# Layer 0 query weights in 128 + 64 rows, key units around layer 1's query projection, the norm root ahead of the key rests, expert halves released one by one

**Trace summary.** One profiled execution on the slowest core, in us unless ns is written; L12 is line 12 of the kernel. 1 busy time (PEld: TensorE's weight loads), 2 busy tenths in 40 slices (PEclk: granted clock), 3 DMA queues, 4 the chain that ended last, 5 costly groups with the idle time before them and its releaser, 6 DMA issues.

```text
span 1358.7 us, 28116 instructions
## 1 busy us (share of the span) xinstructions
PE 1240.2 (91%) x12607; PEld 942.9 (69%) x12607; DVE 759.4 (56%) x581; ACT 572.3 (42%) x808; POOL 363.6 (27%) x215
## 2 busy tenths in 40 slices
PE   4999899999979999999999999897999999697875
PEld 4786698787756666767777777675877878484411
DVE  1632779897425776663333333545998989543311
ACT  0220555874314444444333433255777778102100
POOL 5320215542415556663432433300000000000000
PEclk9999999999989999999999999998999999798999
DMA  9677644444323333343224223177767565275897
GB/s 268 242 279 309 230 132 140 134 137 147 114 104 110 138 125 124 125 147 132 94 110 161 102 94 134 53 302 277 267 241 260 204 218 190 76 297 186 317 409 305
DMA packets 56406, 252.54 MB, mean 186 GB/s; under 512 B 6736, under 2 KB 8400, under 8 KB 37920
## 3 DMA queue, kind: packets, MB, share of 16 engines
q1 hardware_dynamic: 49232, 236.80, 47.6%
q10 hardware_dynamic: 6048, 11.01, 2.4%
q0 software_dynamic: 1008, 2.95, 0.6%
HBM read 199.10 MB, written 51.64 MB: 185 GB/s over the span
## 4 chain that ended last, share of the span: by engine, by line
PE 71%; DVE 11%; issue 6%; DMA 6%; SPq 4%; ACT 1%; POOL 0%; DVEq 0%; POOLq 0%
PE pk L876 18%; PE pk L623 9%; PE pk L886 9%; PE pk L900 6%; PE pk L929 6%; PE pk L917 5%; DVE big L1736 4%; PE pk L600 3%; PE pk L592 3%; PE pk L912 2%; DMA big<-in_wv 2%; DVE big L1713 2%; SPq L449 2%; PE pk L833 2%; PE pk L579 1%
## 5 line engine op out<-in xcount | busy, mean ns | idle before, releaser
L1713 DVE TENSOR_REDUCE big<-pk 128x4 f32<-128x2048 f32 (+1 forms) x100 | 224.9, 2249 | 247.4 <-PE pk L900 247.2
L1736 DVE TENSOR_TENSOR big<-big 128x2048 f32<-128x2048 f32 x97 | 222.4, 2292 | 35.3 <-ACT big L1342 17.0
L1160 ACT ACTIVATE big<-pk 128x512 f32<-128x512 f32 (+4 forms) x137 | 81.7, 610 | 360.0 <-PE pk L623 125.2
L1323 ACT ACTIVATE big<-pk,cols 128x512 f32<-128x512 f32 (+1 forms) x100 | 68.1, 681 | 209.6 <-PE pk L876 209.6
L553 POOL TENSOR_TENSOR key_l<-big,key_h 128x512 fp32r<-128x512 f32 (+1 forms) x100 | 125.1, 1274 | 85.2 <-ACT key_h L1160 85.2
L523 POOL TENSOR_TENSOR fill_l<-big,fill_h 128x512 fp32r<-128x512 f32 x56 | 95.4, 1707 | 157.3 <-ACT fill_h L1160 157.3
L1342 ACT ACTIVATE big<-pk 128x1536 f32<-128x1536 f32 (+2 forms) x98 | 123.8, 1263 | 0.0
L929 PE MATMUL pk<-big 128*32 128x128 f32 x3136 | 110.5, 278 | 12.4 <-issue 11.1
L506 POOL TENSOR_TENSOR rstd<-var,mhalf 128x1 f32<-128x1 f32 x9 | 5.0, 551 | 421.9 <-DVE var L1754 307.5
L917 PEld LDWEIGHTS pk<-big 32*128 32x128 f32 x3136 | 107.9, 188 | 12.4 <-issue 8.6
L917 PE MATMUL pk<-big 32*128 32x128 f32 x3136 | 109.5, 272 | 6.8 <-issue 6.8
(11 more groups left out here) (321 smaller groups left out, 2286.6 us busy)
## 6 DMA issues: line engine op xcount, KB each, us to landing
big<-in_moe SPq DMA_DIRECT2D x96, 512.0 KB, 14.4
big<-in_ctxT SPq DMA_DIRECT2D x24, 1024.0 KB, 6.9
k_spill<-big SPq DMA_DIRECT2D x24, 1024.0 KB, 4.8
big<-k_spill SPq DMA_DIRECT2D x24, 1024.0 KB, 5.0
big<-v_spill SPq DMA_DIRECT2D x24, 1024.0 KB, 5.4
v_spill<-big SPq DMA_DIRECT2D x10, 1024.0 KB, 4.8
v_spill<-big SPq DMA_DIRECT2D x36, 256.0 KB, 3.3
big<-in_ctxT SPq DMA_DIRECT2D x34, 256.0 KB, 3.0
```

Source lines behind the costliest of these rows:

```text
L1160: return nc.scalar.activation(dst, src, ACT.Copy)
L1713: V.tensor_reduce(peak[:, b, 4 * g:4 * g + 4], pk[:, 0:4, 0:KEYS[b]], AX, ALU.max).then_inc(max_done, 1)
L1736: V.tensor_tensor(p_sum, p_sum, p_T[T % 2], ALU.add).then_inc(added, 1)
```

**Starting point.**

| | before |
|---|---|
| time, median of 3 (lowest to highest), us | 1364.69 (1362.29 to 1368.45) |
| the profiled execution: time, span, us | 1360.49, 1358.7 |
| TensorE, VectorE, ScalarE, GpSimd busy | 91%, 56%, 42%, 27% |
| TensorE in the chain that ended last | 71% |
| first loads: issue to landing of dq (384 KB), uq (1536 KB), qr (1536 KB), uk (1024 KB), wv (1024 KB), us | 8.1, 14.5, 21.4, 24.6, 32.1 |
| first loads: issued at, in the same order, us | 2.59, 3.06, 3.53, 4.00, 8.14 |
| granted clock, 378 to 390.5, 390.5 to 396.5, 396.5 to 405.5, 405.5 to 409 us | 1.00, 0.71, 0.62, 1.00 |
| ScalarE's copies of the first key units of layer 1 start at, us | 381.93, 384.65, 387.37 |
| variance of layer 1's first norm, its root on GpSimd, start us | 379.79, 392.73 |
| key units of block 1 start at, us | 405.5 (0.9 behind the projection) |
| DMA engines' busy share, 1260 to 1290 and 1290 to 1320 us | 0.78 (304 GB/s), 1.03 (409 GB/s) |

**Reference program.**

```python
x = x + L0_xattn(layernorm(x), ctx)   # latent queries of width 192, 9 context rows a token, rope
x = x + L0_attn(layernorm(x))         # attention, then a Mamba block
x = x + L0_ffn(layernorm(x))          # ternary weights
x = x + L1_xattn(layernorm(x), ctx)   # int8-like fake quantization, all 12544 context tokens
x = x + L1_attn(layernorm(x))
x = x + L1_ffn(layernorm(x))          # 32 experts, 4 a token, and a shared one

# in L0_xattn
q_c = q @ W_dq                                        # 512 -> 192
q_nope = (q_c @ W_uq)                                 # 192 -> 16 heads x 128
q_rope = rope(q_c @ W_qr)                             # 192 -> 16 heads x 64
# in L1_xattn
q = qdq(x) @ qdq(wq).T + bq
k, v = split(cond @ wkv.T + bkv)
out = qdq(softmax(q @ k.T / sqrt(Dh)) @ v) @ qdq(wp).T + bp
# in L1_ffn, for the experts
Y = (silu(Xp @ W_gate) * (Xp @ W_up)) @ W_down
```

**Patch.** The layer 0 query weights of width 192 were held in two chunks of 96 rows; now a chunk of 128 and one of 64. The 64-row chunks of both weights stand in one tile (`qb`), rows 0 to 63 for the plain part and 64 to 127 for the rotated part, and the latent's second chunk is computed twice, once for each half of the partitions. The latent projection waits for the `dq` load alone. In layer 1, three key units of block 0 no longer wait for x, two key units of block 1 stand around the query projection, and two score groups follow them. GpSimd takes the norm root after the rests of context block 1. In the expert loop the first halves of the gate and up weights are loaded again after half of the group's matmuls, and groups that free nothing no longer wait.

```diff
--- before.py
+++ after.py
@@ -57,7 +57,7 @@
 NEG = 1.0e30
 
 
-L0X_W = dict(dq=0, uq=768, qr=4864, uk=8960, kr=11008, kvc=11136, uv=11648, wo=13696)
+L0X_W = dict(dq=0, uq=1024, qb=3072, qr=5120, uk=8960, kr=11008, kvc=11136, uv=11648, wo=13696)
 L0X_T = dict(g=21888, gT=26496, g2=31104, qn=32256, qr=34304, qa=36352,
              kcT=768, kcb=8320, kr=1920, krT=3072, krm=4864, vm=6016, vneg=7168,
              kb=26496, s=32256, pT=21888, ocT=23936, ohT=28288)
@@ -224,7 +224,7 @@
         gathered = sem("gathered")
         gathered2 = sem("gathered2")
         loads = {n: sem("ld_" + n) for n in (
-            "x cst seg l0x_a l0x_b l0x_c l0x_d l0x_o cols rows0 wv l0a_a l0a_b l0a_c l0a_d l0a_o w1 w2 w3 l1x_wq l1x_wp l1x_k "
+            "x cst seg l0x_q l0x_a l0x_r l0x_b l0x_c l0x_d l0x_o cols rows0 wv l0a_a l0a_b l0a_c l0a_d l0a_o w1 w2 w3 l1x_wq l1x_wp l1x_k "
             "ctx0 ctx1 l1a_q l1a_k l1a_o router shared shared_d").split()}
         gate_up_in = [[sem(f"ld_gate_up_{part}{s}") for s in range(SLOTS)] for part in "ab"]
         down_in = [sem(f"ld_down{s}") for s in range(SLOTS)]
@@ -290,6 +290,7 @@
         first_t = [4 * b for b in range(BLOCKS)]
 
         gu_done = sem("gate_up_done")
+        gu_half = sem("gate_up_first_half_done")
         eg_done = sem("expert_exp_done")
         h_done = sem("expert_h_done")
         hT_done = sem("expert_h_turned")
@@ -318,9 +319,10 @@
             sp.dma_start(seg_i[:, 0:1], A["seg"].rearrange("a t -> t a")).then_inc(L["seg"], 16)
             sp.dma_start(seg_i[:, 1:1 + P], A["seg"].broadcast_to([P, P])).then_inc(L["seg"], 16)
             w = L0X_W
-            load(R(w["dq"], 768), "dq", "l0x_a")
-            load(R(w["uq"], 4096, rows=96), "uq", "l0x_a")
-            load(R(w["qr"], 4096, rows=96), "qr", "l0x_b")
+            load(R(w["dq"], 1024), "dq", "l0x_q")
+            load(R(w["uq"], 2048), "uq", "l0x_a")
+            load(R(w["qb"], 2048), "qb", "l0x_a")
+            load(R(w["qr"], 2048), "qr", "l0x_r")
             load(R(w["uk"], 2048), "uk", "l0x_b")
             load(R(w["kr"], 128), "kr", "l0x_c")
             load(R(w["kvc"], 512), "kvc", "l0x_c")
@@ -478,16 +480,18 @@
                 load_expert(e)
             for q in range(GROUPS):
                 freed = [e for e in range(PER * q + SLOTS, PER * q + SLOTS + PER) if e < NE]
-                if freed:
-                    sp.wait_ge(gu_done, q + 1)
-                for part in range(2):
-                    for e in freed:
-                        load_gate_up(e, part)
+                if not freed:
+                    continue
+                sp.wait_ge(gu_half, q + 1)
+                for e in freed:
+                    load_gate_up(e, 0)
+                sp.wait_ge(gu_done, q + 1)
+                for e in freed:
+                    load_gate_up(e, 1)
                 if q == 0:
                     sp.wait_ge(*pe_s["su6"])
                     load_expert(12)
-                if freed:
-                    sp.wait_ge(dn_done, q + 1)
+                sp.wait_ge(dn_done, q + 1)
                 for e in freed:
                     load_down(e)
             sp.wait_ge(*dve_s["x6"])
@@ -556,12 +560,12 @@
             for b in range(BLOCKS):
                 if b == 1:
                     pool.wait_ge(wk_split, 1)
-                if b == 2:
-                    inverse_root(4, 4)
                 nt = TILES[b]
                 pool.wait_ge(ctx_upper, b + 1)
                 nc.gpsimd.tensor_tensor(ctx_l[b % 2][:, 0:nt], ctx_raw[b % 2][:, 0:nt],
                                         ctx_h[b % 2][:, 0:nt].bitcast(F32), ALU.subtract).then_inc(ctx_split, 1)
+                if b == 1:
+                    inverse_root(4, 4)
                 if b >= 1:
                     key_low_parts(b - 1)
             key_low_parts(BLOCKS - 1)
@@ -629,29 +633,35 @@
             w, t = L0X_W, L0X_T
             pe.wait_ge(L["cst"], 16)
             turn_x(0, 0)
-            pe.wait_ge(L["l0x_a"], 32)
+            pe.wait_ge(L["l0x_q"], 16)
             pe.wait_ge(*dve_s["xT0"])
-            wdq = R(w["dq"], KC, 192)
+            wdq = R(w["dq"], KC, 2 * P)
             for h in range(2):
                 for c in range(KC):
-                    m = mm(pk[0:96, 1, h * P:(h + 1) * P], wdq[:, c, h * 96:(h + 1) * 96], xT[:, c, :],
+                    m = mm(pk[:, 1, h * P:(h + 1) * P], wdq[:, c, h * P:(h + 1) * P], xT[:, c, :],
                            start=(c == 0), stop=(c == KC - 1))
             m.then_inc(*pe_s.done("q_latent0"))
             pe.wait_ge(*dve_s["qc0"])
-            qc = R(w["dq"], 2, P, rows=96)
-            wuq = R(w["uq"], 2, 2048, rows=96)
+            pe.wait_ge(L["l0x_a"], 32)
+            qc = R(w["dq"], 2, P)
+            wuq, wqb = R(w["uq"], H, P), R(w["qb"], H, P)
+
+            def rope_bank(h):
+                return pk[:, (6 + h // 4) % 8, (h % 4) * P:(h % 4 + 1) * P]
+
             for h in range(H):
-                for c in range(2):
-                    m = mm(bank4(2, h), wuq[:, c, h * P:(h + 1) * P], qc[:, c, :], start=(c == 0), stop=(c == 1))
+                mm(bank4(2, h), wuq[:, h, :], qc[:, 0, :], start=(h % 4 == 0), stop=False, skip_group_check=True)
+            for h in range(H):
+                m = mm(bank4(2, h), wqb[0:64, h, :], qc[0:64, 1, :], start=False, stop=True, skip_group_check=True)
             m.then_inc(*pe_s.done("q_nope0"))
-            pe.wait_ge(L["l0x_b"], 32)
-            wqr = R(w["qr"], 2, 2048, rows=96)
+            pe.wait_ge(L["l0x_r"], 16)
+            wqr = R(w["qr"], H, P)
             for h in range(H):
-                b = (6 + h // 4) % 8
-                for c in range(2):
-                    m = mm(pk[:, b, (h % 4) * P:(h % 4 + 1) * P], wqr[:, c, h * P:(h + 1) * P], qc[:, c, :],
-                           start=(c == 0), stop=(c == 1))
+                mm(rope_bank(h), wqr[:, h, :], qc[:, 0, :], start=(h % 4 == 0), stop=False, skip_group_check=True)
+            for h in range(H):
+                m = mm(rope_bank(h), wqb[64:128, h, :], qc[64:128, 1, :], start=False, stop=True, skip_group_check=True)
             m.then_inc(*pe_s.done("q_rope0"))
+            pe.wait_ge(L["l0x_b"], 16)
             pe.wait_ge(*dve_s["qn0"])
             pe.wait_ge(*act_s["qn0"])
             wuk = R(w["uk"], H, P)
@@ -934,22 +944,27 @@
             def quantum(what, b, g):
                 (project_keys if what == "k" else project_values)(b, g)
 
-            pe.wait_ge(*dve_s["x3"])
-            pe.wait_ge(*dve_s["wqT4"])
-            pe.wait_ge(*act_s["wqT4"])
             pe.wait_ge(fill_copied, FILLED)
             pe.wait_ge(wk_split, 1)
             pe.wait_ge(ctx_split, 1)
             for what, c, g in quanta(0):
+                if g == 3:
+                    pe.wait_ge(*dve_s["x3"])
                 quantum(what, c, g)
+            pe.wait_ge(*dve_s["wqT4"])
             turn_x(4, 0)
+            pe.wait_ge(ctx_split, 2)
+            quantum(*quanta(1)[0])
             pe.wait_ge(*dve_s["xT4"])
+            pe.wait_ge(*act_s["wqT4"])
             project_T(1, R(t["wqT"], KC, D), xT, 4, KC).then_inc(*pe_s.done("q4"))
-            pe.wait_ge(*dve_s["q4"])
+            quantum(*quanta(1)[1])
+            scores(0, 0)
+            scores(0, 1)
             for b in range(1, BLOCKS):
                 pe.wait_ge(ctx_split, b + 1)
                 tail = 0
-                for what, c, g in quanta(b):
+                for what, c, g in quanta(b)[2 if b == 1 else 0:]:
                     if b == BLOCKS - 1 and what == "v" and tail < 4:
                         scores(b, tail)
                         tail += 1
@@ -1110,6 +1125,8 @@
                         e = PER * q + j
                         m = mm(pk[32 * j:32 * j + CAP, 3 + q % 2, :], xg[:, c, e, :], slot_gate_up(e)[:, c, :],
                                start=(c == 0), stop=(c == KC - 1), skip_group_check=True)
+                    if c == 1:
+                        m.then_inc(gu_half, 1)
                 m.then_inc(gu_done, 1)
 
             def turn_h(q):
@@ -1455,7 +1472,7 @@
             link(V.tensor_scalar(sc[:, 9:10], sc[:, 8:9], -8.0, 0.0, ALU.add, ALU.max))
             step(V.tensor_scalar(idx[:, :], jrow, sc[:, 9:10], None, ALU.add), "idx")
             dve.wait_ge(*pe_s["q_latent0"])
-            step(V.tensor_copy(R(w["dq"], 2 * P, rows=96), pk[0:96, 1, 0:2 * P]), "qc0")
+            step(V.tensor_copy(R(w["dq"], 2 * P), pk[:, 1, 0:2 * P]), "qc0")
             two("q_nope0", t["qn"], 2, key="qn0")
             dve.wait_ge(*pe_s["q_rope0"])
             qr = R(t["qr"], NB, H, TB)
@@ -1944,9 +1961,11 @@
     co, si = ropet[:, 0:32].T, ropet[:, 96:128].T
     a["ropes"] = cc([np.tile(co, (4, 1)), np.tile(cc([si, -si]), (2, 1))], axis=1).astype(np.float32)
     p = "L0_xattn_W_"
-    a["dq"] = _chunks(I[p + "dq"])
-    a["uq"] = _chunks(I[p + "uq"], 96)
-    a["qr"] = _chunks(_swapped(I[p + "qr"].reshape(192, H, 64)).reshape(192, -1), 96)
```

(5 more changed lines are left out.)

**Predicted.** TensorE was taken to hold the end wherever the change acts, except near the end, where it waits for expert weights. Gains of 1 + 10 + 1.8, about 13 us of 1364.7, gave 1352 us, 8 in 10 between 1346 and 1358.5.

**Effect.** The edit saved 1.6% of the run time.

The changed kernel took 1342.54 us (median of 4, 1336.13 to 1344.32) against 1364.15 us, a ratio of 0.9836 with a 95% interval of 0.9805 to 0.9867. Measured once more beside its parts it took 1348.26 us against 1364.63 us, a ratio of 0.9881 (0.9846 to 0.9916). So the gain is 16 to 22 us where 13 had been forecast.

The account below looks back on a forecast made before the run.

Parts of the forecast that it names:

- The start: Layer 0's latent moves into the wait for loads; the query projection's two 1024 KB loads land near 20.5: about 1 us gained.
- The keys: Layer 1: waits and slow clock worth 12 us removed, against a new score group wait; net 9.5 to 10.5 us, kept.
- the forecast wait of the second score group: Layer 1: the second score group directly follows the first and waits for its maximum, about 2.5 us with handover.
- The experts: Expert loop: releasing first halves after half a group restarts the weight stream 1.8 us earlier, and this reaches the end.
- The way to the other side: Layer 0 start: 128 query multiplications at 226 ns instead of 116 after idling, 14 us more, ending at 1366 us.

**Why the time fell further than predicted.**

The forecast was 1352 us, a sum of 1 us at the start, 10 us at layer 1's keys and 1.8 us at the experts. The direction was right, and each of the three parts made its own stage shorter; the first term was far too small, because the reasoning behind it failed.

**The start: 1 us forecast, 5 to 8 measured. This is the step that failed.** The main cause of the surplus is that the query weight loads now go to all 128 rows of SBUF instead of 96, which raised the rate at which data came in from 236 to 424 GB/s. The prediction took the pace at which the old 1536 KB query load had come in (10.7 to 17.5 us) and let the two new ones of 1024 KB come in at that pace, at about 20.5 us. They were complete at 15.1. It also counted nothing for the loads queued behind them. The old pace was a property of transfers over 96 rows of SBUF and not of the machine at that moment: between 10 and 17 us the kernel before moved 236 GB/s and the changed one 424 GB/s, with all DMA engines busy in both. The kernel before with its two loads padded to 128 rows, more bytes and nothing else changed, moved 420 GB/s there and was 3.5 us shorter (interval from 0.8 us longer to 7.8 shorter). The layer 0 part alone was 8.4 us shorter (5.2 to 11.9). The same part with each of its loads cut into 96 and 32 rows moved 224 GB/s and was 0.1% longer than the kernel before (0.9989 to 1.0032). So it is the row count of the transfers that lets this part gain; with slow transfers the smaller waits and the new layout bring nothing that can be measured. With fast ones they may bring some: the first product with the value weights starts at 53.13 us in the kernel before, at 49.57 in the padded one and at 48.45 with the layer 0 part alone. How the 8.4 us divide between rows and layout was not measured; the time of the padded kernel is too uncertain for it.

It reached further than the query weights, because everything queued behind them came sooner too: the value weights 7.4 us (ScalarE's rounding of them starts at 32.89 instead of 40.25), the gathered context rows landed 8.0 us after issue instead of 14.5, and the first product with the value weights ran 6.5 us earlier. The rows of the gathers, in the kernel before and in the changed one:

```profile
big<-in_ctx,idx POOLq DMA_INDIRECT x9, 14.5
```

```profile
big<-in_ctx,idx POOLq DMA_INDIRECT x9, 8.0
```

Those 6.5 us are the best of three traces: in the changed kernel measured again and with the layer 0 part alone it is 4.6 and 4.7 us. On the way to layer 1 a part of it is lost in this pair of traces: from 189 to 211 us the granted clock of the changed kernel is 0.77, and in the kernel before 0.72 for only 12 us, from 199 to 211, that is 5.1 against 3.4 us of full clock missing. Layer 1's x stands at 372.0, 373.7 and 374.0 us in the three traces with the new loads (mean 373.2), and at 375.8, 377.9 and 379.7 in the three with the old ones (mean 377.8): 4.6 us. The kernel with 96 and 32 rows has 381.0. The padded kernel has 379.4 although its first value product came 3.6 us sooner than in the kernel before; the likely cause is the clock, of which about 13.6 us were missing up to 370 us against 5.1. With unchanged loads that sum is 5.1 to 10.2 us, so x's arrival moves by some microseconds from trace to trace.

**The keys: 9.5 to 10.5 us net forecast, 7.9 measured.** Up to the third key unit of block 1 (a unit is 12 matmuls that make keys) the count was right: it starts 26.7 us after x's last addition and not 37.3, a gain of 10.6 us, with the forecast wait of the second score group (2.56 us) already in it. The prediction then took it that the key stage behind keeps this gain. It missed what that wait does to the clock. The unit and score group behind it take 5.4 us instead of 3.9, at a granted clock of 0.57. In the work by stretches of the changed kernel (from:to, us, busy time of TensorE, its weight loads, VectorE, ScalarE and GpSimd, granted clock, DMA share, GB/s):

```profile
394.00:399.00 5.00, 2.21 (x26) 1.31 (x26) 2.68 (x3) 3.12 (x3) 1.65 (x1) 1.00 0.01 2
399.00:403.00 4.00, 4.00 (x12) 3.05 (x11) 2.15 (x1) 0.00 (x0) 4.00 (x2) 0.57 0.00 0
```

TensorE was busy for 2.21 of the 5 us ahead of it. Another 1.1 us goes at the scores of the last block (to the second of its maxima 5.8 us instead of 5.0, and 0.4 us ahead of them); there the granted clock is 0.66 from 862 to 872 us, and 0.83 in the 10 us of the kernel before that hold the same work. One reading was off without weight in the sum: the norm root stood 12.9 us behind its variance, and the 13.4 us of the prediction is how long VectorE was idle. The part alone was 8.6 us shorter by its time (4.6 to 12.7), 7.9 by its trace.

**The experts: 1.8 us forecast, 1.3 to 2 measured.** The reload comes 1.7 us sooner against the first group (1.97 instead of 3.68 us after its start), the DMA engines are full from there (409 GB/s from 1268 to 1290 us), and the stage is 1.3 us shorter on average of the traces. The halves alone measured 2.0 us with an interval from 2.0 longer to 6.0 shorter.

**The way to the other side** was that TensorE, idle between latent and query projection, would run the 128 query multiplications at the latent's 226 ns. The mechanism is real and its price was too high. Where the loads came late (96 + 32 rows), TensorE idled 6.86 us and its first 32 entries took 5.73 us instead of 3.8; from the 33rd on they ran at 120 ns. That is 1.9 us and not 14. In the changed kernel the idle time was 1.38 us and the first 32 took 3.81; measured again it was 1.58 us and they took 5.54, and with the layer 0 part alone 1.64 and 5.38. So the changed kernel pays about 1.7 us for this in some executions and nothing in others. The granted clock in the profile's rows stands at 1.00 there in all three, so this is read from the lengths of the entries alone; with the late loads the rows have 0.65 from 17 to 24 us.

**The sum.** 4.6 + 7.9 + 1.3 is 13.8 us by the stages of the traces, and 19 by the three parts' own times; the two measurements of the whole gave 22 (1342.54 us, 3.5 below the range) and 16 (1348.26 us, inside it), and their intervals overlap. So a part of what the first measurement lies below the forecast is scatter. The first pair of traces is 17.6 us apart, and 3.3 of them lie in the attention, where the change does nothing. The two traces of the changed kernel are 5.7 us apart: 2.0 up to layer 1's x, of which 1.9 stand already at the first value product, 2.0 in the attention, 1.4 between attention and experts and 0.3 in the experts. Why the attention's length moves stays open.

**What to carry to other kernels.**

A load's pace in the profile is that of its shape: before a landing is extrapolated to a load of another shape, look for one of the new shape in the same trace (the trace of the kernel before had it: 406 GB/s from 28 to 34 us, behind the 96-row loads). The loads over 96 rows slowed everything queued behind them here, and padded to 128 rows they landed sooner although they held a third more bytes; what the padding alone is worth in time, 3.5 us, is not clear of zero. When TensorE must wait in a new place, price the wait and also the lower clock that can follow it: 2.56 us of wait were followed here by 1.6 us of slower matmuls. And take more than one trace of a kernel before a difference of 2 or 3 us is put down to a change.

**What the runs showed of the hardware.**

- A transfer over 96 rows of SBUF kept the DMA engines at a busy share of 1.00 and moved 236 GB/s; over 128 rows it was 1.01 and 424 GB/s. It held for rows of 16 KB (236 and, padded, 420 GB/s) and of 8 KB (224 as 96 + 32 rows, and 424). The busy share doesn't tell the pace.
- The slow transfers slowed others that ran beside them: gathers issued by GpSimd at the same times landed after 14.5 us (median) beside 96-row loads, after 8.0 beside 128-row ones, and after 9.9 beside the padded ones.
- A stretch of 5 us in which TensorE was busy for 2.21 us was followed by 4 us at a mean granted clock of 0.57, most of them at the lower of its two levels, 1.2 GHz. The Trainium skill, TensorE: Matmul & The Clock Gate, section "Part 1: The HAM clock gate (the "warmup" mystery)", describes such a gate, which is throttled by default and opened by activity; these rows agree with it.
- The attention stage of one and the same code took 274.3 to 278.6 us in eight traces. A difference of 3 us between two single traces shows nothing there.
